# Attention of later chunks interleaved with the feed-forward of the chunk before

### What does this kernel compute?

```python
def attn_block(src):                                  # q = k = v = src, no projections
    attn = sliding_window_attention(qkv, qkv, qkv, W=256)
    x = layernorm(src + attn, g1, c1)
    ff = max(x @ W1 + b1, 0) @ W2 + b2                # 1024 -> 4096 -> 1024
    return layernorm(x + ff, g2, c2)
u = layernorm(src + attn_block(src))
logits = u @ Wg.T + bg
topw, topi = top_k(softmax(logits), 2); topw /= topw.sum()
out = sum over experts e of weight_e * ((silu(u @ w1e_gate.T) * (u @ w1e_up.T)) @ w2e.T)
return layernorm(u + out)
```

### What was edited?

The first 10 pairs keep slots of their own. The other 22 pairs go into the feed-forward's slots: the last 6 pairs of chunk 1 into the up slots of chunk 0, and the 8 pairs of chunks 2 and 3 into slots 0 to 40 of chunks 1 and 2. PSUM is divided anew: in the feed-forward, the up and the down products share two banks, and the scores have one buffer of two banks where they had two. SBUF too: x keeps ten tiles where it kept sixteen; the finished u of tiles 0 to 5 is written to DRAM, and read back in the experts' stage. The adds of b2 (GpSimd before) and of the input x0 (VectorE after a load before) become DMA transfers that accumulate into the x tile. The W1 ring has 5 places (13 for the last chunk) where it had 6. W2 is loaded in 16 parts, 13 of them before the feed-forward begins. All ten blocks of expert 0 are loaded after the last up slot.

```diff
-NW1 = 6
+NPRO = 10
+NW1 = 5
+NW1E = 8
 NOG = 16
 NR = 18
+RT = 10
+SPILL = NT - RT
...
-FFN0 = NU * (NPAIR + 1)
+FFN0 = NU * (NPRO + 1) + 9
 FFN1 = FFN0 + 64 * CH
-SLOTS = FFN1 + 13
+SLOTS = FFN1 + 20
...
+def pair_slot(i):
+    if i < NPRO:
+        return NU * i
+    c, p = divmod(i, NP)
+    return FFN0 + 64 * (c - 1) + NU * (p - (NPRO - NP if c == 1 else 0))
+SCORES = {pair_slot(i) + u: (i, u) for i in range(NPAIR) for u in range(NU)}
+VALUES = {}
+LAST_VALUES = []
+for _i in range(NPAIR):
+    _s = pair_slot(_i) + NU
+    if _i < NPRO:
+        VALUES.update({_s + j: (_i, (j,)) for j in range(4)})
+        LAST_VALUES.append(_s + 3)
+    else:
+        VALUES.update({_s: (_i, (0,)), _s + 1: (_i, (1, 2)), _s + 2: (_i, (3,))})
+        LAST_VALUES.append(_s + 2)
+TAKEN = {s + (i >= NPRO): i for i, s in enumerate(LAST_VALUES)}
+_first = [NU * 9 - 1 + 4 * t if t < 4 else down_slot(t // 4 - 1, 0, 0, 0) + 12 + 4 * (t % 4) for t in range(NT)]
+_second = [FFN0 + 64 * (t // 4) + ((40, 56, 66, 76) if t // 4 < CH - 1 else (40, 48, 56, 64))[t % 4] for t in range(NT)]
+NORM1 = [{_first[t] + s: t for t in range(NT)} for s in range(4)]
+CAST, TURN = [{_first[t] + s: t for t in range(NT)} for s in (5, 6)]
+NORM2 = [{_second[t] + s: t for t in range(NT)} for s in (0, 1, 2, 3, 4, 7, 8, 9, 12, 14, 15, 17, 18)]
...
+LOAD_K, LOAD_V = {}, {}
+for _i in range(3, NPAIR):
+    LOAD_K[pair_slot(_i - 3) + 4 if _i < NPRO + 2 else pair_slot(_i - 2) + NU] = _i
+for _i in range(2, NPAIR):
+    LOAD_V[pair_slot(_i - 2) + 4 if _i < NPRO + 2 else LAST_VALUES[_i - 2] + 1] = _i
+TAKEN_LAST = LAST_VALUES[-1] + 2
+LOAD_W2 = {4 + NU * p if p < 10 else (53, 56, 59)[p - 10] if p < 13 else up_slot(0, 6 * (p - 12)): p for p in range(16)}
...
-        self.x0s = put("x0s", [128, NT, D], F32)
...
+        self.h = put("h", [128, 32, CT], BF16)
+        ring = self.at
         self.w1s = put("w1s", [128, NW1, 1024], BF16)
         self.yt = put("yt", [128, FC, CT], BF16)
-        self.yb = put("yb", [128, D], BF16)
-        hid = self.at
-        self.h = put("h", [128, 32, CT], BF16)
-        self.e = put("e", [128, RING, 1024], BF16, hid)
-        self.kq = put("kq", [128, 4, 1024], BF16, hid + RING * 2048)
-        tail = self.at
-        self.rows = put("rows", [128, 2, D], F32)
-        side = self.at
-        self.msk = put("msk", [128, 256], BF16)
-        self.vt = put("vt", [128, 3, 8 * VW], BF16)
-        self.rz = put("rz", [128, 2, 8], F32)
-        self.tmp = put("tmp", [128, 512], F32)
-        self.at = side
-        self.xr = put("xr", [128, D], F32)
+        self.e = put("e", [128, 8, 1024], BF16)
+        self.kq = put("kq", [128, 2, 1024], BF16)
+        self.vt = put("vt", [128, 2, 8 * VW], BF16)
+        self.rows1 = put("rows1", [128, 2, D], F32)
+        rows = self.at
+        self.rows2 = put("rows2", [128, 2, D], F32)
+        tiles = self.at
+        self.x0s = put("x0s", [128, RT, D], F32)
...
+        found = banks(("pyt_f", 1024, BF16), ("ps_f", 1024, F32), ("pr0", 512, F32), ("pr1", 512, F32))
+        self.pr = found[2:4]
...
+        if s in SCORES:
+            i, u = SCORES[s]
+            n = NU * i + u
+            kq, at, loaded, count = k.keys(i)
+            if u == 0:
+                pe.wait_ge(loaded, count)
+            if i >= NPRO:
+                ps = k.ps0
+                pe.wait_ge(k.exped, n)
+            else:
+                ps = k.ps[n % 2]
                 if n >= 2:
                     pe.wait_ge(k.exped, n - 1)
...
+        if FFN0 <= s < FFN1:
+            c, q = divmod(s - FFN0, 64)
+            if q < 32:
+                n = 32 * c + q
+                if q == 0:
+                    pe.wait_ge(k.y_ready, 4 * c + 4)
+                p, count = W1_AT[n]
+                pe.wait_ge(k.d_w1[p], 16 * count)
+                if q >= 2:
+                    pe.wait_ge(k.hidden, n - 1)
+                elif c:
+                    pe.wait_ge(k.z_done, 8 * c - 1 + q)
+                else:
+                    pe.wait_ge(k.exped, NU * NPRO)
+                w1 = k.w1(n)
+                for kc in range(FC):
+                    ins = pe.matmul(k.pr[q % 2][:], w1[:, 128 * kc:128 * kc + 128], k.yt[:, kc, :],
+                                    start=(kc == 0), stop=(kc == FC - 1))
+                ins.then_inc(k.upped, 1)
...
+            g.dma_start(out=k.x(t), in_=bass.AP(k.b2.tensor, 0, [[0, 128], [1, D]]), accum_op=ALU.add
+                        ).then_inc(k.d_b2[t % 4], 16)
...
+        t = XADD.get(s)
+        if t is not None:
+            g.wait_ge(k.add2, t + 1)
+            g.dma_start(out=k.x(t), in_=bass.AP(k.x0.tensor, 128 * t * D, [[D, 128], [1, D]]), accum_op=ALU.add
+                        ).then_inc(k.d_xa[t % 2], 16)
...
+        t = UNIT.get(s - 1)
+        if t is not None and t < SPILL:
+            sp.wait_ge(k.u_done, t + 1)
+            sp.dma_start(out=spilled(k, t), in_=k.x(t)).then_inc(k.d_sp[t % 2], 16)
+        t = UNIT.get(s - 3)
+        if t is not None and t < SPILL:
+            sp.wait_ge(k.d_sp[t % 2], 16 * (t // 2 + 1))
+            sp.wait_ge(k.u_cast, t + 1)
+            load_x(k, sp, t + RT)
...
+        if e == 3:
+            for t in range(SPILL):
+                sp.dma_start(out=k.u(t), in_=spilled(k, t)).then_inc(k.d_back, 16)
```

More of the change, by code:

```diff
@@ L87, in turned_before, with taken_count @@
     return TURNS[i - 1][1:] if i else None
+LOAD_K, LOAD_V = {}, {}
[5 more added lines that the diff above has]
+LOAD_W2 = {4 + NU * p if p < 10 else (53, 56, 59)[p - 10] if p < 13 else up_slot(0, 6 * (p - 12)): p for p in range(16)}
+W1_AT = []
+for _n in range(32 * CH):
+    _m = (_n - 32 * (CH - 1)) % (NW1 + NW1E)
+    _p = _n % NW1 if _n < 32 * (CH - 1) else (32 * (CH - 1) + _m) % NW1 if _m < NW1 else _m
+    W1_AT.append((_p, 1 + sum(p == _p for p, _ in W1_AT)))
+def taken_count(i):
+    return i + 1 + min(max(i + 1 - 2 * NP, 0), NP)
 class Core:
@@ new lines, in memory @@
+        self.msk = put("msk", [128, 256], BF16)
+        self.rz = put("rz", [128, 2, 8], F32)
+        self.w1e = put("w1e", [128, NW1E, 1024], BF16, hid + 32768 + 2048 * NW1 + 8192)
+        self.tmp = put("tmp", [128, 512], F32, bf + 6144)
+        self.ep = put("ep", [128, 2 * NU, 1024], BF16, hid)
+        self.kqp = put("kqp", [128, 4, 1024], BF16, hid + 2 * NU * 2048)
+        self.tmpp = put("tmpp", [128, 512], F32, hid + 2 * NU * 2048 + 8192)
+        self.vtp = put("vtp", [128, 3, 8 * VW], BF16, tiles + 8 * 4096)
@@ L200, in memory @@
+        self.e1 = (put("e1a", [128, FC, 2048], BF16, ring), put("e1b", [128, FC, 2048], BF16, arena))
+        self.e2 = (put("e2a", [128, FC, D], BF16, ring + 32768), put("e2b", [128, FC, D], BF16, arena + 32768))
+        self.u4 = put("u4", [128, 4, D], F32, arena + 49152)
+        self.u2 = put("u2", [128, 2, D], F32, rows)
+        self.og = put("og", [128, NOG, D], BF16, ring)
         self.sq = put("sq", [128, NT, D], BF16, arena)
-        self.at = tail
+        end = self.at
+        self.at = hid
@@ L209, in memory, with x, u, exps @@
         self.shift = put("shift", [128, NT], F32)
+        self.at = bf
+        self.sg = put("sg", [128, 3, HALF], BF16)
+        self.osb = put("osb", [128, 3, D], BF16)
+        self.at = end
+    def x(self, t):
+        return self.x0s[:, t % RT, :]
+    def u(self, t):
+        return self.u4[:, t, :] if t < 4 else self.u2[:, t - 4, :] if t < SPILL else self.x(t)
+    def exps(self, n):
+        return (self.ep, n % (2 * NU), 2 * NU) if n < NU * NPRO else (self.e, n % 8, 8)
+    def keys(self, i):
+        if i < NPRO:
+            return self.kqp, i % 4, self.d_k[i % 4], 16 * (i // 4 + 1)
+        i -= NPRO
+        return self.kq, i % 2, self.d_k[4 + i % 2], 16 * (i // 2 + 1)
+    def values(self, i):
+        if i < NPRO:
+            return self.vtp, i % 3, self.d_v[i % 3], 16 * (i // 3 + 1)
+        i -= NPRO
+        return self.vt, i % 2, self.d_v[3 + i % 2], 16 * (i // 2 + 1)
+    def w1(self, n):
+        p = W1_AT[n][0]
+        return self.w1s[:, p, :] if p < NW1 else self.w1e[:, p - NW1, :]
     def banks(self):
@@ L314, in semaphores @@
         self.d_os = [sem(f"d_os{i}") for i in range(3)]
-        self.d_og = [sem(f"d_og{i}") for i in range(NOG)]
+        self.d_og = [sem(f"d_og{i}") for i in range(NOG // 2)]
         self.d_out = sem("d_out")
@@ L339, in tensor_front @@
                 if n >= 2:
                     pe.wait_ge(k.exped, n - 1)
[L341 to L349, removed]
@@ L350, in tensor_front @@
-                ins.then_inc(k.scored, 1)
-            if i >= 1 and u < 4:
-                i, j = i - 1, u
+            col = 0
+            for kt, j0, nb in UNITS[u]:
+                for h in range(2):
+                    r = slice(64 * h, 64 * h + 64)
+                    ins = pe.matmul(ps[:, 512 * h + 128 * col:512 * h + 128 * (col + nb)],
+                                    kq[r, at, 128 * kt:128 * kt + 128],
```

(182 more changed lines are left out.)

273 lines of the change are left out of this document (109 added, 164 removed).

### Where does the old version spend its time?

One profiled execution on the slowest core, in us unless ns is written; L12 is line 12 of the kernel. 1 busy time (PEld: TensorE's weight loads), 2 busy tenths in 40 slices (PEclk: granted clock), 3 DMA queues, 4 the chain that ended last, 5 costly groups with the idle time before them and its releaser, 6 DMA issues.

```text
span 1323.4 us, 20094 instructions; the slowest of 8 cores (1309.7 to 1323.4 us)
## 1 busy us (share of the span) xinstructions
PE 1069.9 (81%) x6985; PEld 575.9 (44%) x6985; DVE 512.3 (39%) x1140; ACT 442.6 (33%) x581; POOL 334.8 (25%) x488
## 2 busy tenths in 40 slices
PE   4766666798988998899889941799999999999920
PEld 2433333443433443344344420557566566575600
DVE  2475748430552055205620561122222222223776
ACT  5878676532123312331232011111111111111126
POOL 1124212132134313431341132011010110102665
PEclk9765555699999999999999985799999999999965
DMA  9799995499639903990398358999998899962447
GB/s 213 133 180 141 179 146 95 74 174 222 210 81 151 135 17 79 153 134 17 86 151 118 71 109 166 177 177 157 172 177 164 166 172 164 184 112 76 125 119 270
DMA packets 102619, 186.80 MB, mean 141 GB/s; under 512 B 44876, under 2 KB 45004, under 8 KB 99952
## 3 DMA queue, kind: packets, MB, share of 16 engines
q0 software_dynamic: 46288, 126.01, 58.5%
q1 hardware_dynamic: 56224, 59.42, 15.7%
HBM read 251.85 MB, written 37.75 MB: 219 GB/s over the span
## 4 chain that ended last, share of the span: by engine, by line
PE 51%; DMA 14%; issue 10%; DVE 10%; ACT 7%; POOL 6%; DVEq 0%; SPq 0%; ACTq 0%; POOLq 0%
PE ph L382 12%; PE pz L395 10%; PE pg L464 10%; PE pu L464 10%; ACT e L500 5%; PE pob L479 5%; DMA os<-osb 4%; DMA w1s<-W1p 4%; DMA vt<-x0v 2%; POOL og L975 2%; PE pv L363 2%; DMA a<-xs 2%; PE ps L345 1%; DVE tmp L584 1%; POOL x0s L912 1%
## 5 line engine op out<-in xcount | busy, mean ns | idle before, releaser
L382 PE MATMUL ph<-yt,w1s 128*128 128x512 bf16 x1024 | 238.2, 391 | 13.2 <-DMA w1s<-W1p 8.0
L395 PE MATMUL pz<-w2s,h 128*128 128x512 bf16 x1024 | 227.3, 379 | 0.0
L500 ACT ACTIVATE e<-ps,shiftc 128x1024 bf16<-128x1024 f32 x160 | 173.3, 1114 | 51.7 <-PE ps L345 46.1
L382 PEld LDWEIGHTS ph<-yt,w1s 128*128 128x128 bf16 x1024 | 99.5, 100 | 141.8 <-issue 36.2
L395 PEld LDWEIGHTS pz<-w2s,h 128*128 128x128 bf16 x1024 | 98.2, 98 | 112.3
L508 ACT ACTIVATE h<-ph,b1s 128x512 bf16<-128x512 f32 x128 | 87.8, 686 | 159.0 <-PE ph L382 159.0
L786 DVE TENSOR_TENSOR a<-sg,pu 128x320 bf16<-128x320 bf16 x128 | 62.3, 487 | 198.3 <-ACT sg L554 198.3
L554 ACT ACTIVATE sg<-pg 128x320 bf16<-128x320 f32 x128 | 56.0, 437 | 236.5 <-PE pu L464 234.8
L363 PE MATMUL pv<-vt,e 128*128 128x65 bf16 x1280 | 86.3, 234 | 57.2 <-DVE tmp L584 44.4
L960 POOL DMA_DIRECT2D w1s<-W1p x128 | 71.3, 559 | 172.0 <-PE ph L382 154.3
L363 PEld LDWEIGHTS pv<-vt,e 128*128 128x128 bf16 x1280 | 68.2, 122 | 105.9 <-issue 105.9
(11 more groups left out here) (113 smaller groups left out, 1101.6 us busy)
## 6 DMA issues: line engine op xcount, KB each, us to landing
w1s<-W1p POOLq DMA_DIRECT2D x128, 256.0 KB, 7.1
e1a<-w1tt POOLq DMA_DIRECT2D x32, 512.0 KB, 11.6
e1b<-w1tt POOLq DMA_DIRECT2D x32, 512.0 KB, 12.6
xs<-uT SPq DMA_DIRECT2D x4, 2560.0 KB, 40.9
os<-osb SPq DMA_DIRECT2D x40, 256.0 KB, 5.8
vt<-x0v POOLq DMA_DIRECT2D x32, 260.0 KB, 7.1
x0s<-x SPq DMA_DIRECT2D x16, 512.0 KB, 15.3
kq<-x0f POOLq DMA_DIRECT2D x32, 256.0 KB, 6.0
```

The source lines that it names most:

```text
L382: ins = pe.matmul(k.ph[n % 3][:], k.w1s[:, n % NW1, 128 * kc:128 * kc + 128], k.yt[:, kc, :], start=(kc == 0), stop=(kc == FC - 1))
L395: ins = pe.matmul(k.pz[nb][:], k.h[:, jc, 128 * j:128 * j + 128], k.w2s[:, jc, 512 * nb:512 * nb + 512], start=(jc == 0), stop=(jc == 31))
L500: act.activation(k.e[:, s % RING, :], k.ps[s % 2][:], AF.Exp, bias=k.shiftc[:, 0:1], scale=1.0).then_inc(k.exped, 1)
```

### What were the times without the change?

| what | before |
| --- | --- |
| time, median of 3 runs | 1329.71 us (1323.12 to 1330.35) |
| time of the profiled execution | 1324.49 us |
| its span, slowest core | 1323.4 us |
| PE (TensorE matmul) busy | 1069.9 us, 81% |
| DVE (VectorE) busy | 512.3 us, 39% |
| ACT (ScalarE) busy | 442.6 us, 33% |
| POOL (GpSimd) busy | 334.8 us, 25% |
| DMA queue that GpSimd issues (q0) | 126.01 MB, 58.5% of 16 engines |
| mean granted TensorE clock, profiled core | 0.882 |

### Did it help?

Run time went up by 2.9%.

The changed kernel took 1367.73 us (median; 1330.03 us before), a ratio of 1.0289 with a 95% interval of 1.0241 to 1.0336. The forecast was 1262 us, range 1228 to 1300. In the two later sessions the kernel before took 1318.65 and 1322.16 us, so kernels of different sessions are compared by their ratios, and their stage times only to some microseconds.

A forecast was written before the change was run, and what follows sets the result against it. It took attention as a latency chain from TensorE over ScalarE and VectorE, and up phases as bound by GpSimd-queue loads about equally with TensorE. 1330 - 75 (feed-forward ends earlier) + 7 (x0 add) = 1262 us, range 1228 to 1300.

The forecast's parts named there:

- Fusing 22 pairs into the feed-forward saves their own slots, 180 us, and TensorE pays back 73 us inside the feed-forward.: Attention: 22 pairs at 8.2 us leave their own slots; in the feed-forward TensorE does their work at an estimated 3.3 us each.
- a forecast of 75: Front: the feed-forward was to end 75 us earlier, near 683 us where it ended near 758 us.
- the old end: Feed-forward of the kernel before: its end was taken as near 758 us.
- the four down phases: Feed-forward: four down phases were taken at about 59 us each.
- the three fused up phases: Feed-forward: three up phases with attention fused in were taken at 90 us each.
- the last up phase: Feed-forward: the up phase after the three fused ones was taken at 62 us.
- a forecast of 115: Prologue of ten pairs, with first norm, turn and 13 parts of W2 moved forward: taken at 115 us.
- the forecast's parts (82, 10 and 47 us): Prologue: 82 us for ten pairs, ten for the exposed first norm and turn, 47 us for 26 loads' worth of W2.
- A fused slot is bound by loads about as much as by TensorE, 90 us for a phase.: Fused up phases: 48 W1 and K/V loads take 87 us, TensorE needs about 87 us; 90 us taken for each.
- The accumulating add of x0 costs a few microseconds on the last tiles; I take 7.: End of the feed-forward: the accumulating add is exposed for the last tiles and adds 7 us.
- The way to slower that was named: Fused slots: transfers queue behind W1 and K/V loads, VectorE waits, TensorE stalls; 86 us over 96 slots, about 1348 us; slower 0.06.
- The experts and the end stay.: Experts' stage and end of the kernel: no change in time was forecast.

### Why was the prediction wrong?

The main cause: the add of the input x0 was turned from a 1.23 us VectorE instruction on data loaded beforehand into a transfer that is issued when the norm is done and waited for three slots (about 5 us) later. VectorE, which walks its list in order, stands 85.0 us for 15 of these 16 landings on the slowest core, and everything that it serves stands with it. With the transfers and their waits left out (and the read-back of u spread) the kernel took 1266.45 us, 0.9583 of before; with them the same kernel took 1332.46 us, 1.0081 of before. That is 66 us. With the same tiles moved to DRAM in their stead and no wait it took 0.9636 of before, so about 59 us are the wait. The second cause: the read-back of six tiles of u in one piece, ahead of the experts' output stores, cost 2.1 of the 2.9 percentage points, since spreading it alone brought the ratio from 1.0289 to 1.0081.

- "Fusing 22 pairs into the feed-forward saves their own slots, 180 us, and TensorE pays back 73 us inside the feed-forward." Right. On core 3 the feed-forward began at 112 us where it began at 253 us. With the x0 transfers gone its own length grew by 75 us, from 524 to 599 us; with them it grew by 131 us. The net gain of the front was 62 us (713 us against 775 us, median of the cores) for a forecast of 75. That it came so near is in part luck: the forecast put the old end at 758 us, 17 us too early, since it took the end of a window for the end of the phase, and the new one at 683 us, 30 us too early, and the two errors mostly cancel. Of the new end's error, on core 3 with the transfers gone, 18 us are the four down phases (254 us for 236), 8 us the three fused up phases and 5 us the last up phase (67 us for 62, the length of the same misplaced window). The prologue took 111 us for a forecast of 115, but the forecast's parts (82, 10 and 47 us) add up to 139, and it didn't say which of them overlap.
- "A fused slot is bound by loads about as much as by TensorE, 90 us for a phase." Right as far as runs show: with the x0 transfers gone the three fused up phases of core 3 lasted 96, 91 and 90 us. In the changed kernel the first lasted 101 us with DMA at 1.02, and TensorE waited 20.6 us for W1 in it; in the rest of the front it waited 0.5 us for W1. That is the one phase where loads are seen to bind, and it is not what made the kernel slow.
- "The accumulating add of x0 costs a few microseconds on the last tiles; I take 7." This is the step that failed. It priced the latency only where no TensorE work is left, as if work behind could hide it. But the statistics that need the result stand three slots behind the issue, about 5 us; the landing took 5.3 to 23.8 us (median 7.9), and the instruction behind the wait frees the product bank for TensorE. With the kernel's read-back spread, the term measured 66 us, not 7: about 13 us where no down product is left, and about 47 us in the front, which the forecast had put at nothing. Half-idle TensorE also lost its clock: 0.88 granted in the last up and down phases, against 0.97 and 1.00 when the waits were gone.
- The way to slower that was named (the transfers queue behind loads, VectorE waits in order, 1348 us) was the mechanism, with a chance of 6%. It was put into the fused slots, in proportion to their loads. In fact at most 15.0 of the 85.0 us fall in the fused up phases; nearly every tile waits, in down phases too, and the longest wait (23.1 us) comes where no attention is left, behind expert weights that the same change had brought together in one place. Moving those weights behind the transfers took 17 us off. So that its 86 us lie near the 66 us measured is in part luck: the place was another. The profile before could have shown this: loads of 256 KB in GpSimd's queue took 10.8 us to land in an up phase, against three slots, about 5 us, that the change gives.
- "The experts and the end stay." Wrong by 2.1 percentage points. The forecast has no term for what stands behind the read-back of u in SyncE's queue. On core 0, the stores behind the read-back made ScalarE wait 13.7 us and the expert lasted 64.3 us in place of 52.9. On the slowest core the stall was longer, a transpose that held the queue for 64.0 us; it was gone on every core when the read-back was spread, but how the one leads to the other, two experts on, is not shown.

The Trainium skill, "DMA: Bandwidth & Descriptors", in its "Rules for kernel authors", advises to issue a transfer early, compute, and wait for its semaphore late. The runs agree that it is the wait and not the transfer that costs: the wait three slots behind the issue cost about 59 us, and the same amount of data moved to DRAM without the wait about 7 us, within the uncertainty. No run moved the wait later.

What stays open: the kernel with the x0 add put back on VectorE was not run, since its buffer, 4 KB in each partition, has no room beside the ten tiles of x. So the 66 us are what the transfers and their waits cost, not what a working kernel would win back.

### What carries over to other kernels?

Before a compute instruction is replaced by an accumulating transfer, write down issue, landing and first use for each tile: the engine that waits at the first use stands with all that is behind it in its list. If the landing can't be given more room than it takes under load, it is no saving, however short the instruction was that it replaced. And a transfer that is wanted much later (a read-back, the next stage's weights) belongs behind those that are wanted soon, or in pieces between them, since one queue serves both.

### What was not expected of the hardware?

- Accumulating transfers of the same 512 KB landed in 5.3 us and in 23.8 us. What stood ahead in the queue that GpSimd issues makes the difference: with the weight blocks put behind, the wait of 21.8 to 23.9 us for the longest (read-back spread, all cores) became 4.85 us for the same tile on the slowest core.
- The transpose of 640 rows that holds SyncE's queue for about 17 us held it for 64.0 us on one core and 49.6 us on another, in the profiled run of the kernel that reads 3 MB back in one piece. DMA was then busy at 1.29 of its engines' time in the stretch from 1080 to 1180 us, and moved 102 GB/s; the stretch before had 183 GB/s.
- Idle TensorE is paid twice: with the read-back spread, the mean granted clock of core 3 was 0.891 with the waits and 0.910 without them.
